# A tenth field looked up by matmul in the last pair of a recommendation tower, with the last pair rearranged

## What was changed

- In the last pair, field 11 is no longer gathered but looked up like the nine others. Its table (1250 rows) is loaded over columns of `dense` that belong to pairs already done, rounded by ScalarE into `table_hi[0]` and split by VectorE into `table_lo[0]` during the lookups of the last pair, with two g-banks and a t-bank as staging; its one-hot goes into `onehot[0]`, its result into the bank that the first sum of layer 1 uses next.
- The gathered fields come in groups of 4, 4, 4, 3, 2 in place of 4, 4, 3, 3, 3, in all pairs; in the last pair the last group has one field.
- In the last pair the transposes of the second tile's last group, and their copy, come after layer 2's second half.
- Of the nine shift DMAs of the last tile GpSimd issues four in place of two, SyncE five in place of seven.
- The output layer of the last two tiles is done by TensorE alone, with `w3` as weights, in place of two steps on VectorE and a sum by ones.
- In the tail one wait moves behind the first dense matmul, and the last but one pair is peeled from the loop.

```diff
+EXTRA_FIELD = 11
+GATHER_FIELDS = tuple(f for f in range(FIELDS) if f not in ONEHOT_FIELDS + (EXTRA_FIELD,)) + (EXTRA_FIELD,)
-GROUP_AT = (0, 4, 8, 11, 14, 17)
+GROUP_AT = (0, 4, 8, 12, 15, 17)
-POOL_SHIFTS = 2
+POOL_SHIFTS = 4
+def group_fields(s, g):
+    return GROUP_AT[g], GROUP_AT[g + 1] - (is_last(s) and g == NGRP - 1)
...
             step(0, True, False)
-            with eng.Fori(1, PAIRS - 1) as s:
+            with eng.Fori(1, PAIRS - 2) as s:
                 step(s, False, False)
+            step(PAIRS - 2, False, False)
             step(PAIRS - 1, False, True)
...
+            def load_extra():
+                sp.wait_ge(h1_summed, M1 * extra_over_pairs)
+                table = tables[EXTRA_FIELD].rearrange("(p t) d -> p t d", t=KTS[0])
+                for begin, end in ((0, EVEN_ROWS), (EVEN_ROWS, KROWS)):
+                    sp.dma_start(extra_raw[begin:end, :, :], table[begin:end, :, :]).then_inc(extra_table_loaded, 16)
+                sp.wait_ge(onehot_made, K1H * (PAIRS - 1) + 1)
+                sp.dma_start(ids[:, 0:PAIR], ids_extra.broadcast_to([128, PAIR])).then_inc(extra_ids_loaded, 16)
...
                 if not first:
                     store_y(y_begin, y_made)
+                if not load_more:
+                    load_extra()
...
-                    for n in range(GROUP_AT[g], GROUP_AT[g + 1]):
+                    for n in range(*group_fields(tile // 2, g)):
...
+            def split_extra():
+                for i, (begin, end) in enumerate(extra_at):
+                    dve.wait_ge(extra_staged, i + 1)
+                    dve.tensor_tensor(table_lo[0][0:KROWS, begin:end, :], extra_raw[:, begin:end, :], staged_extra(i),
+                                      ALU.subtract).then_inc(extra_split, 1)
+            def make_extra_onehot():
+                dve.wait_ge(extra_ids_loaded, 16)
+                dve.wait_ge(lookup_done, K1H * PAIRS - ONEHOT_SLOTS + 1)
+                dve.tensor_tensor(
+                    onehot[0][0:KROWS, :, :],
...
                     for k in range(between, K1H):
+                        if k == 6 and is_last(s + 1):
+                            split_extra()
                         make_onehot(s + 1, k, False)
+                    if is_last(s + 1):
+                        make_extra_onehot()
...
-            for u in range(2):
-                multiply_outputs(PAIRS - 1 + u, TILE)
...
+            def round_extra():
+                act.wait_ge(extra_table_loaded, 32)
+                act.activation(table_hi[0][0:KROWS, :, :], extra_raw, ACT.Copy).then_inc(extra_hi_ready, 1)
...
+                for i, (begin, end) in enumerate(extra_at):
+                    act.activation(staged_extra(i), table_hi[0][0:KROWS, begin:end, :].bitcast(f32),
+                                   ACT.Copy).then_inc(extra_staged, 1)
...
                     copy_lookup(s, k)
+                    if k == 2 and is_last(s):
+                        round_extra()
+                    if k == K1H - 1 and is_last(s):
+                        copy_extra()
...
+                late = NGRP - 1 if last else NGRP
+                copy_transposes(s, 1, range(2, late))
                 if not first:
                     relu2(s - 1, range(1, M2))
+                copy_transposes(s, 1, range(late, NGRP))
...
+            def look_up_extra():
+                pe.wait_ge(onehot_made, K1H * PAIRS + 1)
+                pe.wait_ge(extra_split, len(extra_at))
+                pe.wait_ge(lookup_copied, K1H * PAIRS - 1)
+                for kt in range(KTS[0]):
+                    for part, table in enumerate((table_hi[0], table_lo[0])):
+                        last_mm = pe.matmul(x_bank[K1H % 2][:, 0:PAIR], table[0:KROWS, kt, :], onehot[0][0:KROWS, kt, :],
+                                            start=kt + part == 0, stop=kt + part == KTS[0])
...
+                    if k == K1H - 1 and is_last(s):
+                        look_up_extra()
...
-                    pe.wait_ge(lookup_copied, K1H * (s + 1) - 1)
+                    pe.wait_ge(lookup_copied, K1H * (s + 1) + (1 if is_last(s) else -1))
...
+            def layer3_of_tile(n, out):
+                for k in range(M2):
+                    pe.wait_ge(h2_ready, M2 * n + k + 1)
+                    last_mm = pe.matmul(out, w3s[:, k:k + 1], hidden2[:, k, 0:TILE], start=k == 0, stop=k == M2 - 1)
+                last_mm.then_inc(y_summed, 1)
...
+                late = NGRP - 1 if last else NGRP
+                transpose_rows(s, 1, range(2, late))
                 if not first:
                     layer2(s - 1, 1)
+                transpose_rows(s, 1, range(late, NGRP))
...
+                layer1_dense(PAIRS - 1 + u, 0, u)
                 if u == 0:
                     pe.wait_ge(y_copied, PAIRS - 1)
...
                 if u == 1:
-                    layer3(PAIRS - 1, TILE, y_bank[0])
+                    layer3_of_tile(PAIRS - 1, y_bank[0])
...
-            layer3(PAIRS, TILE, y_bank[1])
+            layer3_of_tile(PAIRS, y_bank[1])
```

More of the change, by code:

```diff
@@ L27 @@
 TABLE_ROWS = (1250, 1000, 1000) * 3
-GATHER_FIELDS = tuple(f for f in range(FIELDS) if f not in ONEHOT_FIELDS)
+EXTRA_FIELD = 11
+GATHER_FIELDS = tuple(f for f in range(FIELDS) if f not in ONEHOT_FIELDS + (EXTRA_FIELD,)) + (EXTRA_FIELD,)
 K1H, NGATHER = len(ONEHOT_FIELDS), len(GATHER_FIELDS)
@@ L61 @@
 TBANKS = 3
+EXTRA_BANK = 2
 COLUMN_GROUPS = [(g - 2, g) for g in range(NEIGHBOURS, 2, -3)] + [(1, 2)]
@@ L70, with is_last, build @@
 SHIFTS = len(COLUMN_GROUPS)
-POOL_SHIFTS = 2
-def build(nc, ids_gather, ids_onehot, dense_t, tables, identity, row_index,
+POOL_SHIFTS = 4
+def is_last(s):
+    return isinstance(s, int) and s == PAIRS - 1
+def group_fields(s, g):
+    return GROUP_AT[g], GROUP_AT[g + 1] - (is_last(s) and g == NGRP - 1)
+def build(nc, ids_gather, ids_onehot, ids_extra, dense_t, tables, identity, row_index,
           w_pairs, w_dense, b1, w2, b2, w3, y_out):
@@ L146, in parts_split, with staged_extra @@
             return parts_of(k)[-1][0] + 1
+        extra_raw = dense[0:KROWS, 0:KTS[0] * D].rearrange("p (t d) -> p t d", d=D)
+        extra_over_pairs = KTS[0] * D // PAIR
+        extra_at = [(0, 4), (4, 8), (8, KTS[0])]
+        def staged_extra(i):
+            begin, end = extra_at[i]
+            if i == 2:
+                return t_bank[EXTRA_BANK][0:KROWS, 0:end - begin, :]
+            return g_bank[i][0:KROWS, :].rearrange("p (t d) -> p t d", d=D)[:, 0:end - begin, :]
         def staged_hi(n, kt):
@@ L170, in build @@
         table_split = sem("table_split")
+        extra_table_loaded = sem("extra_table_loaded")
+        extra_ids_loaded = sem("extra_ids_loaded")
+        extra_hi_ready = sem("extra_hi_ready")
+        extra_staged = sem("extra_staged")
+        extra_split = sem("extra_split")
         onehot_made = sem("onehot_made")
@@ L354, in make_onehot @@
                     ALU.is_equal).then_inc(onehot_made, 1)
+            def split_extra():
[8 more added lines that the diff above has]
+                    onehot[0][0:KROWS, :, :],
+                    ids[0:KROWS, 0:PAIR].unsqueeze(1).broadcast_to([KROWS, KTS[0], PAIR]),
+                    numbers(KTS[0]).unsqueeze(2).broadcast_to([KROWS, KTS[0], PAIR]),
+                    ALU.is_equal).then_inc(onehot_made, 1)
             def copy_blocks(s, u, first):
@@ L365, in copy_blocks, with multiply_outputs @@
                     last_copy.then_inc(gram_copied[0], 1)
-            def multiply_outputs(n, width=PAIR):
+            def multiply_outputs(n):
                 dve.wait_ge(h2_ready, M2 * n + 1)
-                dve.tensor_scalar(first_products[:, 0:width], hidden2[:, 0, 0:width], w3s[:, 0:1], None,
+                dve.tensor_scalar(first_products, hidden2[:, 0, :], w3s[:, 0:1], None,
                                   ALU.mult).then_inc(first_products_made, 1)
@@ L372, in multiply_outputs @@
                 dve.wait_ge(first_products_made, n + 1)
-                dve.scalar_tensor_tensor(products[:, 0:width], hidden2[:, 1, 0:width], w3s[:, 1:2],
-                                         first_products[:, 0:width], ALU.mult, ALU.add).then_inc(products_made, 1)
+                dve.scalar_tensor_tensor(products, hidden2[:, 1, :], w3s[:, 1:2],
+                                         first_products, ALU.mult, ALU.add).then_inc(products_made, 1)
             def step(s, first, last):
@@ L426, in copy_transposes @@
                     act.wait_ge(transposed, NGRP * (2 * s + u) + g + 1)
-                    begin, end = GROUP_AT[g], GROUP_AT[g + 1]
+                    begin, end = group_fields(s, g)
                     act.activation(features[:, u, :, 1 + begin:1 + end],
@@ L476, in copy_lookup, with copy_extra @@
                                ACT.Copy).then_inc(lookup_copied, 1)
+            def round_extra():
+                act.wait_ge(extra_table_loaded, 32)
+                act.activation(table_hi[0][0:KROWS, :, :], extra_raw, ACT.Copy).then_inc(extra_hi_ready, 1)
```

(50 more changed lines are left out.)

## The computation

```python
e = stack([tbl_f[ids[:, f]] for f in range(26)], axis=1)          # 2048 x 26 x 128
combined = concatenate([dense[:, None, :], e], axis=1)            # 2048 x 27 x 128
inter = einsum('bfd,bgd->bfg', combined, combined)[:, iu, ju]     # upper triangle, 351 values
h = concatenate([dense, inter, dense], axis=1)                    # 2048 x 607
h = maximum(h @ W_top1 + b_top1, 0)                               # 512
h = maximum(h @ W_top2 + b_top2, 0)                               # 256
y = h @ W_top3                                                    # 1
```

## Baseline

| what | value |
|---|---|
| time, median of 3 (lowest to highest) | 368.89 us (368.57 to 369.08) |
| the profiled execution's own time / its span | 368.63 us / 366.8 us |
| granted TensorE clock | 0.995 |
| busy: PE / DVE / ACT / POOL | 92% / 66% / 49% / 70% |
| gathers (POOL, L317) | x272, 945 ns each, and 0.30 us of issue before each |
| lookup matmuls (PE, L540) | x1248, 313.1 us summed over overlapping matmuls |
| one copy of a lookup (ACT, L475) | 631 ns |
| the two steps of the output layer on VectorE (L369, L373) | 457 and 451 ns each, 0.36 for the last one |
| chain that ended last | PE 44%, POOL 28%, issue 10%, DVE 8%, DMA 6%, ACT 2% |

### Profiler output for the unedited kernel

One profiled execution on the slowest core, in us unless ns is written; L12 is line 12 of the kernel. 1 busy time (PEld: TensorE's weight loads), 2 busy tenths in 40 slices (PEclk: granted clock), 3 DMA queues, 4 the chain that ended last, 5 costly groups with the idle time before them and its releaser, 6 DMA issues.

```text
span 366.8 us, 9962 instructions
## 1 busy us (share of the span) xinstructions
PE 337.7 (92%) x4018; PEld 314.8 (86%) x4018; DVE 241.9 (66%) x244; ACT 179.7 (49%) x382; POOL 258.5 (70%) x278
## 2 busy tenths in 40 slices
PE   0477789999999999999999999999999989999986
PEld 0576778999899989999899989999899978998785
DVE  6789669948678375938678375938678374943220
ACT  1777864344634545444634545444634545344542
POOL 5777777777777777777777777777777777777210
PEclk9989999999999999999999999999999999999999
DMA  7999693243142522252231622252232512312210
GB/s 156 249 253 253 199 327 93 57 126 114 52 102 54 179 55 70 76 172 61 54 96 53 181 52 72 78 168 62 56 94 53 182 51 66 84 51 52 53 23 0
DMA packets 19269, 38.76 MB, mean 106 GB/s; under 512 B 6742, under 2 KB 9294, under 8 KB 19123
## 3 DMA queue, kind: packets, MB, share of 16 engines
q1 hardware_dynamic: 10482, 20.67, 20.1%
q0 software_dynamic: 8768, 17.85, 18.5%
HBM read 35.36 MB, written 0.01 MB: 96 GB/s over the span
## 4 chain that ended last, share of the span: by engine, by line
PE 44%; POOL 28%; issue 10%; DVE 8%; DMA 6%; ACT 2%; SPq 2%; DVEq 0%
POOL rows L317 28%; PE x_bank L540 19%; PE g_bank L579 9%; DVE onehot L350 6%; PE x_bank L611 4%; DMA blocks<-tbl 4%; PE t_bank L554 4%; PE x_bank L626 3%; DVE table_lo L340 2%; PE x_bank L599 2%; SPq L302 1%; DMA ids<-ids_onehot 1%; ACT features L428 1%; PE g_bank L611 1%; DMA rows<-tbl,index 1%
## 5 line engine op out<-in xcount | busy, mean ns | idle before, releaser
L317 POOL DMA_INDIRECT rows<-tbl,index x272 | 257.0, 945 | 85.0 <-issue 81.4
L350 DVE TENSOR_TENSOR onehot<-ids,row_number 125x2048 fp32r<-125x2048 int32 (+1 forms) x72 | 172.9, 2458 | 15.0 <-PE x_bank L540 14.2
L540 PE MATMUL x_bank<-onehot,table_hi 125*128 125x256 f32 x624 | 158.5, 293 | 20.7 <-DVE table_lo L340 15.7
L540 PE MATMUL x_bank<-onehot,table_lo 125*128 125x256 f32 x624 | 154.6, 287 | 0.0
L540 PEld LDWEIGHTS x_bank<-onehot,table_hi 125*128 125x128 f32 x624 | 121.9, 195 | 24.9 <-issue 23.1
L540 PEld LDWEIGHTS x_bank<-onehot,table_lo 125*128 125x128 f32 x624 | 122.2, 196 | 0.0
L475 ACT ACTIVATE features<-x_bank 128x256 f32<-128x256 f32 x72 | 45.5, 631 | 91.6 <-PE x_bank L540 90.3
L364 DVE COPY blocks<-g_bank 26x208 f32<-26x208 f32 x128 | 46.6, 364 | 60.5 <-PE g_bank L579 55.7
L579 PEld LDWEIGHTS g_bank<-features 128*58 128x58 f32 x2048 | 57.7, 133 | 9.2 <-issue 4.6
L579 PE MATMUL g_bank<-features 128*58 128x52 f32 x2048 | 61.3, 217 | 2.5 <-ACT features L470 1.4
L440 ACT ACTIVATE blocks<-g_bank 26x208 f32<-26x208 f32 x128 | 43.2, 337 | 22.2 <-PE g_bank L579 20.3
(11 more groups left out here) (32 smaller groups left out, 90.5 us busy)
## 6 DMA issues: line engine op xcount, KB each, us to landing
ids<-ids_onehot SPq DMA_DIRECT2D x16, 384.0 KB, 4.8
rows<-tbl,index POOLq DMA_INDIRECT x272, 2.5
blocks<-tbl SPq DMA_DIRECT2D x6, 448.0 KB
ids<-ids_onehot SPq DMA_DIRECT2D x8, 256.0 KB, 3.9
blocks<-tbl SPq DMA_DIRECT2D x3, 560.0 KB
ids<-ids_onehot SPq DMA_DIRECT2D x8, 128.0 KB, 3.2
dense<-dense_t SPq DMA_DIRECT2D x1, 1024.0 KB
w1z<-w_pairs SPq DMA_DIRECT2D x1, 768.0 KB, 8.3
```

The source lines that it names most:

```text
L317: pool.indirect_dma_start(out=rows[u][:, n, :], out_offset=None, in_=tables[GATHER_FIELDS[n]], in_offset=bass.IndirectOffsetOnAxis(ap=inde ...
L350: dve.tensor_tensor(onehot[k % ONEHOT_SLOTS][0:KROWS, :, :], ids[0:KROWS, PAIR * k:PAIR * (k + 1)].unsqueeze(1).broadcast_to([KROWS, KTS[k ...
L540: last_mm = pe.matmul(x_bank[k % 2][:, 0:PAIR], table[0:KROWS, kt, :], onehot[k % ONEHOT_SLOTS][0:KROWS, kt, :], start=kt + part == 0, sto ...
```

## On the chip

Change in run time: +0.64%.

| | before | after |
|---|---|---|
| time, median of 6 | 368.88 us | 371.23 us |
| ratio, 95% interval | | 1.0064 (1.0051 to 1.0077) |
| the profiled execution's own time / span | 368.63 / 366.8 us | 370.99 / 369.2 us |
| granted TensorE clock | 0.995 | 1.00 |

The account below looks back on a forecast made before the run. The prediction took GpSimd's gathers and TensorE to pace the last pair together. The last products start about 3.9 us later, the tail gives 1.2 back, 2.7 net: 371.4 us, 8 times in 10 between 369.3 and 372.9.

Parts of the forecast that it names:

- its rival: Last pair: tenth lookup and one-hot fit into hidden idle time, the end follows the gathers, 366.0 us; chance of faster 0.12.
- The saved gathers are worth at most 0.79 us: Last pair: two gathers fewer save GpSimd 2.5 us, but TensorE at most its 0.79 us wait for the last rows.
- The lookup is 20 matmuls at 0.12 us, 2.4 us: TensorE, last pair: the tenth lookup adds 20 matmuls at a pitch of 0.12 us, 2.4 us.
- VectorE's split and one-hot stall the lookups by 1.3 us: VectorE, last pair: split and 2.8 us one-hot extend its unbroken run to 329.8, stalling the lookups about 1.3 us.
- The result shares its bank with the first sum of layer 1, 0.6 us: TensorE, before layer 1: it waits about 0.6 us for the copy of the extra result from the shared bank.
- Two gathers fewer save three or so transposes, 0.4 us: TensorE, last pair: three or so transposes are taken away, 0.4 us.
- the forecast's own figure: Before the last products: added work and stalls less savings make them start about 3.9 us later.
- The late place of the last transposes leaves a relu and a copy uncovered, 0.8 us: ScalarE, before the last products: with the last transpose behind layer 2, relu and copy stay uncovered, about 0.8 us.
- The tail gives back 1.2 us: After the last products: fewer SyncE shifts and layer 3 without VectorE give 1.2 us back.
- the forecast term: Tail: SyncE issues five shifts in place of seven, 0.8 us each; TensorE's other-tile work caps the gain at about 0.8.
- 0.4 for the output layer: Tail: layer 3 without VectorE saves 0.4 us.

Follow-up runs that it names:

- the rearranged kernel: The change without its tenth field: all 17 fields gathered in the last pair too, the rest of the change kept; 367.01 us, 369.06 for the kernel before beside it.
- the field alone: The kernel before with the tenth lookup added and the last pair peeled, early transposes and old tail kept; 371.82 us, 369.06 for the kernel before beside it.

## Review

### Why the prediction was right

The forecast was 371.4 us, 369.3 to 372.9, slower; measured were 371.23 us against 368.88 before. **The main cause is that a lookup was added to TensorE, which had no slack to take it.** Before the change TensorE waited only 0.79 us for the last gathers, so two gathers fewer could give it no more than that, while the way to the last products, with the lookup and what hangs on it, grew by 3.9 us. With the lookup alone added to the kernel before, the time was 371.82 us (368.69 to 369.46 for the kernel before beside it, median 369.06); with everything but the lookup it was 367.01 us; with 18 of its 20 matmuls taken out of the full change it was 369.24.

The terms of the forecast add up to 2.7 us, which is 371.6; the figure was put 0.2 lower. The 366.0 us of its rival, an end that follows the gathers, is not the sum of its own terms either: 2.5 us of gathers and a tail 1.2 shorter give 365.2.

- *The saved gathers are worth at most 0.79 us.* Right. In the change no wait for rows is left in the last pair: the last gather is issued at 338.97 us and its rows are transposed at 348.84. So the rival, an end that follows the gathers, was wrong. GpSimd, 28% of the chain before, has none of it.
- *The lookup is 20 matmuls at 0.12 us, 2.4 us.* Right: by the chain it starts at 329.46, and the next work at 331.84, 2.38 later. Eighteen matmuls fewer, 2.2 us at this pitch, made the time 2.0 shorter, and the way to the last products 2.10.
- *VectorE's split and one-hot stall the lookups by 1.3 us.* The mechanism was right, its place and size were a little off. The forecast took it for one stall at the end of VectorE's run, in front of the tenth lookup. Most of it fell on the seventh: the split stood in front of that one-hot, and TensorE started its lookup 0.94 later than it would have (1.29 us behind the start of the transposes ahead of it, and 0.35 once 1.28 us of the split are left out). In front of the tenth only some 0.15 was left. Together 1.1, since the three pieces of the split overlapped to 1.52 us in place of the 1.76 of the sum. With only the last 256 of the 1280 columns split the kernel took 369.97 us (368.69 for the kernel before beside it), and the way to the last products was 1.10 shorter. The Trainium skill, "TensorE: Matmul & The Clock Gate", table at its head, says that TensorE's queue may pull weight loads forward while VectorE and ScalarE work strictly in order; the trace agrees for VectorE, whose next one-hot starts at 319.35, only when the last piece of the split (319.02 to 319.43) is all but done.
- *The result shares its bank with the first sum of layer 1, 0.6 us.* Right: a wait of 0.58 for ScalarE's copy, partly filled by one transpose.
- *Two gathers fewer save three or so transposes, 0.4 us.* Too much: the trace has two fewer, at 0.11 us each (eight take 0.87), so 0.2. A gain and a stall, each 0.2 too large, cancelled: with the measured terms the way to the last products is 2.4 + 1.1 + 0.6 + 0.8 - 0.8 - 0.2 = 3.9 us longer, the forecast's own figure, and that it was met to a tenth is in this part luck. (On the clock of the trace the last products start 3.66 later, as TensorE came to the last pair's second group of transposes 0.24 earlier.)
- *The late place of the last transposes leaves a relu and a copy uncovered, 0.8 us.* Right, and worth its own look. With the field, where TensorE comes late itself, the late place costs 0.8 (2.70 us from the transposes to the last products with the early place, 3.50 with the late one): ScalarE's order is now relu and then copy, and TensorE has nothing left to do meanwhile. Undone in the full change, 370.25 us (369.06 beside it). Without the tenth field, where the last rows land late, the rearranged kernel needed 0.3 less for that stretch than the kernel before (3.50 against 3.81), as layer 2 then covers the wait. There the new groups came in together with the late place, and no run has the late place by itself.

The two rows below are ScalarE in the full change: the copy ends at 349.80, and the last products start at 349.85.

```profile
349.04 0.47 ACT L510 ACTIVATE hidden<-x_bank,b2s 128x256 f32<-128x256 f32 x1 [0.99 <-PE x_bank L715]
349.42 0.38 ACT L484 ACTIVATE features<-t_bank 128x128 f32<-128x128 f32 x1
```

- *The tail gives back 1.2 us.* It gave 1.3, in other parts than forecast. The last layer 1 started 1.03 sooner after the last products (11.85 us before, 10.82 after). Of that 0.8 is the forecast term: five shifts from SyncE in place of seven took away the wait of 0.64 for the shifted blocks, and layer 1 followed its dense matmuls after 0.44 us in place of 1.25. The other 0.2, which the forecast had left out, comes from the wait moved behind the first dense matmul (0.65 before, 0.23 after). From there to the last copy it was 0.26 shorter, where the forecast had 0.4 for the output layer. That layer saved 0.38 between the last relu and the last copy and paid back 0.21, as the other tile's output now needs four matmuls in place of two ahead of the last layer 2; the rest is the last layer 1 itself, 0.1 shorter now that it doesn't begin behind a wait. So here too a term that was too large and one left out balanced.

The two halves don't add. The rearrangement alone brought 2.05 us and the field alone cost 2.76, which would make 0.71; the change cost 2.35. Most of the difference lies before the last products, where the field alone adds 3.10 us, the rearrangement alone takes 0.33, and both add 3.90, 1.1 more than the sum. The traces place this 1.1 in one stretch, from the transposes behind layer 2's first half to the last products. Added to the kernel before, the field shortened that stretch from 3.81 us to 2.70, since the wait of 0.79 for the last rows went, with a transpose. Added to the rearranged kernel it left it at 3.50, where the wait was covered already and the uncovered relu and copy stay. The wait can be removed once. Another 0.5 is not placed; it is inside the intervals.

### What to carry to other kernels

Before moving work from one engine to another, read the wait between the two at the place where they meet: it caps what the relieved engine can give (0.79 us here), while an engine that never rests passes the added work on in full (2.4 us here, and its stalls). An order that covers a wait must be judged again whenever another edit changes which side comes last. And work for a feeding engine that "has time" (VectorE was 66% busy) costs all but the lead of the item that it stands in front of, whatever the engine's share: of the 1.52 us of the split 0.94 reached TensorE at the next lookup, so the lead there was some 0.6.

### What the runs showed of the hardware that I had not expected

TensorE and the gathers run closer to a tie than one trace shows. The wait for the last rows of the last but one pair was 0.94 us before, 0.91 in the change, 0.45, 0.28, 0.34 and 0.72 in four of the other kernels, and there was none with the split cut to 256 columns. Ahead of that wait these kernels differ in little beside the groups and the peeled pair, and kernels with the same code there differ too (0.91, 0.34 and 0.72). The time followed the work in the last pair all the same: TensorE came to the second group of transposes of the last pair between 320.88 and 321.50 us in all seven traces. Where the spread comes from was not tried.
